# Attention and int8 layer on one core: the program's head in the order of need, and rounded tiles turned as 16-bit halves

### Which function is being tuned?

```python
qkv = x @ Wqkv + bqkv                      # 16 heads of 32
q_l, k_l = means of q and k over 64 landmarks of 32 tokens
attn1, attn2, attn3 = softmax(q k_l'), softmax(q_l k_l'), softmax(q_l k')
attn2_inv = 6 steps of an iterative pseudoinverse
out = attn1 @ (attn2_inv @ (attn3 @ v)) @ Wout + bout
x = layernorm(x + out)
q_lhs = round(x / lhs_scale); q_rhs = round(rhs / rhs_scale)   # int8, absmax / 127
x = layernorm(x + (q_lhs @ q_rhs) * lhs_scale * rhs_scale)
```

### What does the change do?

The head no longer waits for all raw data. Raw weights land in the buffers that later hold their remainders and are split in place; transfers are issued as keys' weights, two token blocks, `rhs`, and so on. The bias transfers move to ScalarE's queue. The steps that round `rhs` move from VectorE to GpSimd. The waits for copies kept in DRAM move to the first writers of the memory shared with them.

The rounding adds 1.5 * 2^23 + 0x4300, so the low 16 bits of each element are a bf16 number in one-to-one relation with the integer. `TU` turns those halves alone (every second bf16 of the tile), and `QZ` reads them as int16 and subtracts 0x4300.

```diff
-            pe.wait_ge(start_done, 1)
             pe.wait_ge(const_done, CONSTANTS)
+            pe.wait_ge(wk_lo, 1)
...
+            sp.dma_start(WKRAW[:], part(1)).then_inc(wk_in, 16)
+            load_x(0, 0)
+            load_x(0, 1)
+            sp.dma_start(RAWR[:], rhs.rearrange("(c p) n -> p c n", p=P)).then_inc(rhs_in, 16)
+            for d in range(2, 6):
                 load_x(0, d)
-            load_value_weights()
+            sp.dma_start(WVRAW[:], part(2)).then_inc(wv_in, 16)
+            load_x(0, 6)
+            load_x(0, 7)
+            sp.dma_start(WQRAW[:], part(0)).then_inc(wq_in, 16)
+            sp.dma_start(WORAW[:], wout.rearrange("(c p) n -> p c n", p=P)).then_inc(wo_in, 16)
...
             pool.wait_ge(r_max, 1)
-            nc.gpsimd.partition_all_reduce(RALL[:], RAMAX[:], P, RMAX).then_inc(r_all, 1)
+            nc.gpsimd.partition_all_reduce(RSC0[:], RAMAX[:], P, RMAX).then_inc(r_all, 1)
...
             for d in range(DUOS):
                 x_low(0, d)
+            pool.wait_ge(r_inv, 1)
+            for c in range(KC):
+                nc.gpsimd.tensor_tensor(RAWR[:, c, :], RAWR[:, c, :], RINV[:], ALU.mult).then_inc(r_scaled, 1)
+            pool.wait_ge(r_scaled, KC)
+            nc.gpsimd.tensor_scalar(RAWR[:], RAWR[:], MAGIC, None, ALU.add).then_inc(r_whole, 1)
+            pool.wait_ge(r_whole, 1)
+            nc.gpsimd.tensor_scalar(QRHS0[:], RAWR[:], -MAGIC, None, ALU.add).then_inc(r_done, 1)
...
                         for c in range(KC):
-                            mm = nc.tensor.transpose(w[:, c * P:(c + 1) * P], YB[:, s, c * P:(c + 1) * P], IDENT[:])
+                            low = YB[:, s, c * P:(c + 1) * P].bitcast(BF16).rearrange("p (k two) -> p k two", two=2)[:, :, 0]
+                            mm = nc.tensor.transpose(w[:, c * 64:(c + 1) * 64].bitcast(BF16), low, IDENT16[:])
...
-            act.wait_ge(raw_in, 96)
...
+            act.dma_start(BIAS[:], bqkv[0:2 * D].rearrange("(t p) -> p t", p=P), allow_slow_non_contiguous=True
+                          ).then_inc(bias_in, 16)
+            for h in range(2):
+                act.dma_start(VBIAS[64 * h:64 * h + 64], bqkv[2 * D:3 * D].rearrange(
+                    "(a p h d) -> h a p d", a=1, h=2, d=DH)[h].to_broadcast([64, PAIRS, DH])).then_inc(vbias_in, 16)
...
-                        nc.scalar.activation(QT[:, s, :, :], w[:].rearrange("p (c k) -> p c k", c=KC),
+                        nc.scalar.activation(QT[:, s, :, :], w[:, 0:256].bitcast(I16).rearrange("p (c k) -> p c k", c=KC),
                                              ACT.Identity, bias=MAG[:, 1:2]).then_inc(qt_done, 1)
...
+            round_weights(wk_in, WKH, WKRAW, wk_hi, 1)
+            for d in range(DUOS):
+                x_hi(0, d)
+                if d % 2 == 0 and d:
+                    c = d // 2 - 1
...
+                    k_high(0, 0, c, WORK[WORK_BANK["K", 0, c]])
+                if d == 5:
+                    round_weights(wv_in, WSH, WVRAW, w_loaded, 16)
+            k_high(0, 0, 3, WORK[WORK_BANK["K", 0, 3]])
+            round_weights(wq_in, WQH, WQRAW, wq_hi, 1)
+            round_weights(wo_in, WOH, WORAW, wo_hi, 1)
...
+            split_weights(wk_hi, 1, WKL, WKRAW, WKH, wk_lo, 1)
+            x_sums(0, 0)
+            x_sums(0, 1)
+            dve.wait_ge(rhs_in, 16)
+            nc.vector.tensor_reduce(RAMAX[:], RAWR[:].rearrange("p c n -> p n c"), X, ALU.max,
+                                    apply_absolute_value=True).then_inc(r_max, 1)
+            for d in range(2, DUOS):
+                x_sums(0, d)
+                if d % 2 == 0:
+                    k_low(0, 0, d // 2 - 1, WORK[WORK_BANK["K", 0, d // 2 - 1]])
+                if d == 4:
+                    dve.wait_ge(r_all, 1)
+                    first(nc.vector.tensor_scalar(RSC0[:], RSC0[:], 1e-12, 1.0 / 127.0, ALU.max, ALU.mult))
+                    nc.vector.reciprocal(RINV[:], RSC0[:]).then_inc(r_inv, 1)
+                if d == 5:
+                    split_weights(w_loaded, 16, WSL, WVRAW, WSH, w_loaded, 16)
+            k_low(0, 0, 3, WORK[WORK_BANK["K", 0, 3]])
+            split_weights(wq_hi, 1, WQL, WQRAW, WQH, wq_lo, 1)
+            split_weights(wo_hi, 1, WOL, WORAW, WOH, wo_lo, 1)
```

More of the change, by code:

```diff
@@ L20 @@
 BF16 = mybir.dt.bfloat16
+I16 = mybir.dt.int16
 ALU = mybir.AluOpType
@@ L38 @@
 MAGIC = 1.5 * 2.0 ** 23
+MIDDLE = 0x4300
 DUOS = N // 256
@@ L135 @@
 POOL_BATCH = 112
-CONSTANTS = 15
+CONSTANTS = 17
 class Chain:
@@ L170, in build @@
         XL = sb("XL", [P, KC, N], F32R)
-        WQH, WQL, WKH, WKL = (sb(n, [P, KC, D], F32R) for n in ("WQH", "WQL", "WKH", "WKL"))
-        WSH, WSL = (sb(n, [P, KC, D], F32R) for n in ("WSH", "WSL"))
+        WQH, WKH, WSH = (sb(n, [P, KC, D], F32R) for n in ("WQH", "WKH", "WSH"))
+        with ExitStack() as raw:
+            WQRAW, WKRAW, WVRAW = (sb(n, [P, KC, D], F32, raw) for n in ("WQRAW", "WKRAW", "WVRAW"))
+        WQL, WKL, WSL = (sb(n, [P, KC, D], F32R) for n in ("WQL", "WKL", "WSL"))
         IDENT = sb("IDENT", [P, P])
+        IDENT16 = sb("IDENT16", [P, P], BF16)
         EYE = sb("EYE", [P, LM])
@@ L196, in build @@
         with ExitStack() as start:
-            RAWW = sb("RAWW", [P, KC, 3 * D], F32, start)
-            RAWO = sb("RAWO", [P, KC, D], F32, start)
+            sb("OVER_KT_VHL", [P, 32 * 256], F32, start)
             RAWR = sb("RAWR", [P, KC, D], F32, start)
+            WOH = sb("WOH", [P, KC, D], F32R, start)
+            with ExitStack() as raw:
+                WORAW = sb("WORAW", [P, KC, D], F32, raw)
+            WOL = sb("WOL", [P, KC, D], F32R, start)
+            sb("OVER_ETB", [P, 4 * 256], F32, start)
+            QRHS0 = sb("QRHS0", [P, KC, D], BF16, start)
             RAMAX = sb("RAMAX", [P, D], F32, start)
-            RALL = sb("RALL", [P, D], F32, start)
-            RINV = sb("RINV", [P, D], F32, start)
-            QRHS0 = sb("QRHS0", [P, KC, D], BF16, start)
             RSC0 = sb("RSC0", [P, D], F32, start)
+            RINV = RAMAX
         with ExitStack() as phase1:
@@ L251, in build @@
         o_t = out.rearrange("b (t p) d -> (b t) p d", p=P)
-        raw_in, w_hi, w_lo, w_kept = (sem(n) for n in ("raw_in", "w_hi", "w_lo", "w_kept"))
-        r_max, r_all, const_done, start_done = (sem(n) for n in ("r_max", "r_all", "const_done", "start_done"))
+        rhs_in, wk_in, wv_in, wq_in, wo_in, bias_in, vbias_in = (sem(n) for n in (
+            "rhs_in", "wk_in", "wv_in", "wq_in", "wo_in", "bias_in", "vbias_in"))
+        wk_hi, wk_lo, wq_hi, wq_lo, wo_hi, wo_lo, wv_hi = (sem(n) for n in (
+            "wk_hi", "wk_lo", "wq_hi", "wq_lo", "wo_hi", "wo_lo", "wv_hi"))
+        wo_kept, wv_kept, rhs_kept = (sem(n) for n in ("wo_kept", "wv_kept", "rhs_kept"))
+        r_max, r_all, r_inv, r_scaled, r_whole, r_done, const_done = (sem(n) for n in (
+            "r_max", "r_all", "r_inv", "r_scaled", "r_whole", "r_done", "const_done"))
         x_loaded = [sem(f"x_loaded{d}") for d in range(DUOS)]
@@ L313, in _ @@
         def _(sp):
[L314 to L331, removed]
             def load_x(b, d):
@@ L383, in batch, with part @@
                     store(DUOS - 1, s)
-            for d in range(DUOS):
-                load_x(0, d)
-            load_value_weights()
+            def part(n):
+                return wqkv.rearrange("(c p) n -> p c n", p=P)[:, :, n * D:(n + 1) * D]
+            sp.dma_start(WKRAW[:], part(1)).then_inc(wk_in, 16)
[3 more added lines that the diff above has]
+            for d in range(2, 6):
+                load_x(0, d)
+            sp.dma_start(WVRAW[:], part(2)).then_inc(wv_in, 16)
[3 more added lines that the diff above has]
+            sp.dma_start(WORAW[:], wout.rearrange("(c p) n -> p c n", p=P)).then_inc(wo_in, 16)
+            sp.wait_ge(wo_lo, 1)
+            sp.dma_start(wo_d[0], WOH[:].bitcast(F32)).then_inc(wo_kept, 16)
+            sp.dma_start(wo_d[1], WOL[:].bitcast(F32)).then_inc(wo_kept, 16)
+            sp.wait_ge(r_done, 1)
+            sp.dma_start(q_d, QRHS0[:]).then_inc(rhs_kept, 16)
+            sp.dma_start(rsc_d, RSC0[:]).then_inc(rhs_kept, 16)
+            sp.wait_ge(w_loaded, 32)
+            sp.dma_start(wv_d[0], WSH[:].bitcast(F32)).then_inc(wv_kept, 16)
+            sp.dma_start(wv_d[1], WSL[:].bitcast(F32)).then_inc(wv_kept, 16)
+            sp.wait_ge(wo_kept, 32)
+            sp.wait_ge(rhs_kept, 32)
+            sp.wait_ge(wv_kept, 32)
             with sp.Fori(0, BATCH - 1) as b:
@@ L413, in _ @@
             constant(nc.gpsimd.memset(SETTLE[:], 0.0))
-            constant(nc.gpsimd.memset(MAG[:, 0:1], MAGIC))
-            constant(nc.gpsimd.memset(MAG[:, 1:2], -MAGIC))
+            constant(nc.gpsimd.memset(MAG[:, 0:1], MAGIC + MIDDLE))
+            constant(nc.gpsimd.memset(MAG[:, 1:2], float(-MIDDLE)))
+            constant(nc.gpsimd.memset(IDENT16[:], 0.0))
             pool.wait_ge(const_done, n)
```

(32 more changed lines are left out.)

### Where does the old version spend its time?

How to read it: one execution, slowest core, us unless ns; L and a number is a source line. 1 busy time by engine, 2 the same in 40 slices (tenths; PEclk the granted TensorE clock), 3 DMA queues, 4 the chain that set the end, 5 groups by cost and what they waited for, 6 DMA issues and landing times.

```text
span 3131.4 us, 68715 instructions
## 1 busy us (share of the span) xinstructions
PE 2931.9 (94%) x25793; PEld 2597.1 (83%) x25856; DVE 2220.3 (71%) x4205; ACT 1653.5 (53%) x2957; POOL 1165.9 (37%) x1644
## 2 busy tenths in 40 slices
PE   2999989999899998999989999999999999899997
PEld 2888878988789887898878887889878898788885
DVE  5558866588665886568865698556885579855786
ACT  2444665456644565445654456544565446644455
POOL 3003770047600575005840158301682026800276
PEclk9999999999999999999999999999999999999998
DMA  5001220022200221011210112101221021200111
GB/s 213 1 29 55 75 76 2 29 68 62 76 2 29 75 75 56 2 55 56 67 56 2 62 58 68 46 1 62 65 65 42 2 75 63 64 32 22 34 48 48
DMA packets 83635, 157.83 MB, mean 50 GB/s; under 512 B 8256, under 2 KB 41024, under 8 KB 78656
## 3 DMA queue, kind: packets, MB, share of 16 engines
q1 hardware_dynamic: 83264, 152.99, 14.5%
HBM read 114.43 MB, written 38.54 MB: 49 GB/s over the span
## 4 chain that ended last, share of the span: by engine, by line
PE 67%; issue 10%; POOL 9%; ACT 5%; DVE 5%; DMA 3%; SPq 1%; POOLq 0%; ACTq 0%; DVEq 0%
PE WORK L490 8%; PE WORK L492 8%; PE WORK L491 8%; PE EB L628 8%; PE EB L607 4%; PE WORK L596 4%; PE SBANK L490 3%; PE EB L490 3%; PE SBANK L491 3%; PE SBANK L492 3%; PE EB L492 2%; PE SBANK L587 2%; PE EB L491 2%; PE EB L711 2%; PE SBANK L588 2%
## 5 line engine op out<-in xcount | busy, mean ns | idle before, releaser
L304 POOL TENSOR_TENSOR TINY<-HALF 128x1 f32<-128x1 f32 x8 | 1.5, 193 | 1298.9 <-PE SBANK L588 1298.9
L467 POOL TENSOR_TENSOR PR<-PR,SM 128x1024 f32<-128x1024 f32 x128 | 242.6, 1906 | 286.4 <-DVE SM L1070 286.4
L946 DVE SCALAR_TENSOR_TENSOR KT<-WORK,BIAS,KT 64x512 fp32r<-64x512 f32 x256 | 192.0, 750 | 151.1 <-ACT KT L755 148.0
L490 PE MATMUL WORK<-WSH,XH 128*128 128x256 f32 x1024 | 293.2, 286 | 6.1 <-issue 6.0
L490 PE MATMUL SBANK<-XH,WQH 128*128 128x256 f32 x1024 | 295.0, 288 | 0.0
L1029 DVE TENSOR_TENSOR ETB<-WORK,ETB 128x512 fp32r<-128x512 f32 x256 | 174.6, 690 | 167.4 <-ACT ETB L821 165.3
L491 PE MATMUL WORK<-WSL,XH 128*128 128x256 f32 x1024 | 289.8, 283 | 0.0
L492 PE MATMUL WORK<-WSH,XL 128*128 128x256 f32 x1024 | 289.8, 283 | 0.0
L492 PE MATMUL SBANK<-XH,WQL 128*128 128x256 f32 x1024 | 289.5, 283 | 0.0
L491 PE MATMUL SBANK<-XL,WQH 128*128 128x256 f32 x1024 | 289.3, 283 | 0.0
L755 ACT ACTIVATE KT<-WORK,BIAS 64x512 fp32r<-64x512 f32 x256 | 174.9, 683 | 207.2 <-PE WORK L492 203.5
(11 more groups left out here) (174 smaller groups left out, 9294.2 us busy)
## 6 DMA issues: line engine op xcount, KB each, us to landing
XRAW<-in_turned_dram SPq DMA_DIRECT2D x64, 512.0 KB, 4.2
XR<-_attn_hidden_states_dram SPq DMA_DIRECT2D x128, 256.0 KB, 2.7
out_dram<-ZB SPq DMA_DIRECT2D x128, 256.0 KB, 2.1
WSH<-wv_split SPq DMA_DIRECT2D x8, 1024.0 KB, 5.2
WSL<-wv_split SPq DMA_DIRECT2D x8, 1024.0 KB, 7.2
WSH<-wo_split SPq DMA_DIRECT2D x8, 1024.0 KB, 4.9
WSL<-wo_split SPq DMA_DIRECT2D x8, 1024.0 KB, 7.0
QRHS<-q_kept SPq DMA_DIRECT2D x8, 512.0 KB, 5.3
```

What stands on the lines that cost most here:

```text
L467: nc.gpsimd.tensor_tensor(pr, pr, SM[:, s, :].rearrange("p (h a) -> p h a", a=1).to_broadcast([P, HEADS, LM]), ALU.mult).then_inc(b_norm, 1)
L490: nc.tensor.matmul(out_ap, lh, rh, start=start, stop=False)
L946: ins = nc.vector.scalar_tensor_tensor(KT[other, q, toks], w[r, :], BIAS[r, G + g:G + g + 1], KT[r, q, toks].bitcast(F32), ALU.add, sub)
```

### What were the times without the change?

| what | value |
|---|---|
| median of three runs | 3138.37 us |
| profiled execution | 3133.37 us |
| its span | 3131.4 us |
| TensorE matmul busy | 2931.9 us (94%) |
| VectorE, ScalarE, GpSimd busy | 71%, 53%, 37% |
| chain of waits: TensorE, issue, GpSimd | 67%, 10%, 9% |

### Faster or slower?

Run time went up by 0.84%.

The changed kernel took 3166.58 us (median of four, 3164.03 to 3169.05) against 3139.95 for the kernel before (median of four): a ratio of 1.0084, 95% interval 1.0068 to 1.0099, so about 26 us slower where 18 us faster was forecast. The profiled execution took 3164.03 us, its span 3162.2 us, and its mean granted TensorE clock was 0.970, where the profile before had 0.986.

What follows compares the result with a forecast made beforehand. The prediction took TensorE to bound the kernel as a whole, but waits to bound the head and turns. From 3138.4 us it subtracted 7 for the head and 11 for the turns: about 3120 us, range 3102 to 3134.

Steps and rivals of the forecast that it cites:

- The head, forecast 7 us earlier: Start of the kernel: landmark products of the first batch were to start near 71 us, 7 us earlier than 77.98.
- its 71 us: Forecast start of the first batch's landmark products, after adding up the head's waits; 77.98 us before the change.
- The maximum over partitions: In the head: GpSimd now does it ahead of its subtraction, which still takes 18.70 us; no size of its own.
- The bias transfers: In the head: now in ScalarE's queue ahead of the first rounding, which they can hold 7 to 12 us.
- The turn saves what was forecast: Four transposes per rounded tile, all eight batches: about 0.4 us instead of 0.63, 0.2 us less, 26 us in all.
- 11 us of it would come back: Of the 26 us saved in transposes, 11 us were counted, since TensorE often waited for the rounding ahead (81.3 us).
- The counter-case that the prediction named: Interleaved head keeps TensorE waiting until about 85 us and 16-bit halves turn no faster: 3145 us; slower given chance 0.04.

### Why was the prediction wrong?

The change made the kernel 0.84% slower, about 26 us, and both of its parts cost by themselves: with the new head alone the kernel took 3151.3 us and with the new turning alone 3153.9, against 3139.0 before, so 12 and 15 us. The main cause in the head is the interleaving of its steps: without it the full change took 0.03% more than the kernel before and not 0.84%. The main cause in the turning is TensorE's clock behind the shorter turns: with each transpose issued twice the turning's loss fell from 0.47% to 0.16%.

- **The head, forecast 7 us earlier, came 10 us later.** The prediction saw that VectorE's token sums alternate with the key remainders, so that a block waits for three engines in turn, but gave this wait no size of its own in its 71 us. VectorE and ScalarE take their steps in the program's order: a key remainder that waits for TensorE holds up the next token sum, GpSimd's next subtraction waits for that sum, and the next key for the subtraction. So the head became four rounds through four engines, their matmuls at the lower clock level for the most part (0.43 us each instead of 0.23; granted clock 0.59 from 40 to 60 us). With the token steps put ahead of the key steps again, and the two steps for `rhs` behind the second key, the landmark products of the first batch started at 61.85 instead of 88.33 us and the whole kernel fell to a ratio of 1.0003. This is the main cause of the head's loss. The rest of the new head did gain: without the interleaving the landmark products start 16 us earlier than before (61.85 against 77.98).
- **Moving the `rhs` steps to GpSimd was put at nothing.** Beside GpSimd's last step for `rhs`, VectorE's remainder of the output weights took 5.72 us, where the same operation took 2.29 us with GpSimd idle, and the landmark products had to wait until it was through. The difference, 3.4 us, is an estimate of its share in the 10 us; no run took it apart.
- **The maximum over partitions was not told apart from its surroundings.** The forecast counted it as new ahead of GpSimd's subtractions and gave it no time of its own. It stood ahead of them before as well, at 21.89 us, but there GpSimd had 24.85 us to wait for tokens anyway. In the changed kernel the tokens were there, and GpSimd was held from 17.20 to 27.24 us, though the record of the instruction itself is 1.81 us. With the maximum put behind the first two blocks the landmark products started at 81.4 us, so its place cost 7 us.
- **The bias transfers went the other way.** Counted at 7 to 12 us in ScalarE's queue, they took 0.50 and 1.92 us there, and nothing waited for them. Their long issue before (5.40 and 6.62 us), behind three large transfers on SyncE's queue, was not a property of these transfers.
- **The turn saves what was forecast, and the path does not get it.** The forecast was 0.2 us per tile; four transposes 54 ns closer together make 0.22, some 28 us in all. The failed step is the next one, that 11 us of it would come back. TensorE waited for ScalarE's rounding just ahead of the turns, and with the short turn it waited 12 us longer (93 instead of 81). That alone would make the gain small. What made it a loss is the clock: in 10 us around the last two turns of each batch it was below 1.00 in two of seven batches before and in all seven with the new turning alone (0.66 to 0.83), and over the whole program its mean fell from 0.983 to 0.974. With each short transpose issued twice, so more work, the clock there stayed at 1.00 in all seven batches, its mean was 0.983 again, and the loss shrank from 0.47% to 0.16%. Dense work of 1.39 us put elsewhere in each batch, less than half of what the doubled transposes add, left the loss at 0.49%.
- **The counter-case that the prediction named was half right.** It had TensorE waiting until 85 us in the head, close to the 88.33 measured, but all that is slower was given a chance of 0.04. Its other half, halves that turn no faster, was not what happened: they turn at twice the rate and the kernel is still slower.

These lines of two timelines show the last turns of batch 1, first in the kernel before, then in the changed one (start us, us, what, and TensorE's idle time before):

```profile
826.57 0.63 PE L703 MATMUL WORK<-IDENT,YB 128*128 128x128 f32 x4 [0.40 <-ACT YB L872]
829.53 0.63 PE L703 MATMUL WORK<-IDENT,YB 128*128 128x128 f32 x4 [2.33 <-ACT YB L872]
830.38 1.67 PE L711 MATMUL EB<-QRHS,QT 128*128 128x512 bf16 x7 [0.22 <-ACT QT L880]
```

```profile
840.88 0.38 PE L735 MATMUL WORK<-IDENT,YB 128*128 128x128 bf16 x4 [0.40 <-ACT YB L910]
843.84 0.38 PE L735 MATMUL WORK<-IDENT,YB 128*128 128x128 bf16 x4 [2.58 <-ACT YB L910]
844.87 3.00 PE L743 MATMUL EB<-QRHS,QT 128*128 128x512 bf16 x7 [0.64 <-ACT QT L918]
```

From turn to turn both take 2.96 us, because the rounding sets it: the 0.25 us saved in the turn are 0.25 us more of waiting. Then the clock falls, and seven matmuls take 3.00 instead of 1.67 us.

Left open: the 5 us by which the kernel with doubled turns is still slower than before, and what the time at which a batch begins has to do with the loss. The clock also falls more often at the start of phase 2: from 255 to 285 us it was 1.00 before and 0.94 with the short turn, issued once or twice. That stretch lies ahead of the program's first turn, so shorter turns are not its direct cause there, and no run took it apart.

### What carries over to other kernels?

An order of need for transfers is not yet an order for the engines' queues: a step that waits for a result late in the chain, put ahead of a step that feeds the chain's start, closes a ring through the engines. Work that nobody waits for belongs behind the steps that the next stage needs. Ask of a shorter instruction what ended the wait just before it; if that is another engine, the saving becomes idle time, and on TensorE more idle time can cost the clock of the matmuls that follow. Read the granted clock by stage beside every saving on TensorE.

### What did the runs show of the hardware beyond what was expected?

- **A maximum over partitions costs GpSimd more than its record.** Its record is 1.81 us, and 8.23 us without a releaser follow before the next subtraction. Where it stood behind two subtractions, GpSimd's work broke off at 16.63 us (11.97 + 4.66) and went on at 32.79: 16.2 us with both sides. The Trainium skill's page "GPSIMD Engine Reference", section "Instruction dispatch", puts the first call of a newly loaded routine at about 6 us that no instruction of the profile shows; the 6.28 us idle ahead of the maximum in that run agree with it. That the 8.07 us behind it have the same reason is not shown.
- **VectorE beside GpSimd.** In the kernel after, VectorE's remainder of the output weights ran beside GpSimd's last step for `rhs` (timeline; start us, us):

```profile
82.22 5.72 DVE L1154 TENSOR_TENSOR WOL<-WORAW,WOH 128x2048 fp32r<-128x2048 f32 x1
```

```profile
81.82 5.71 POOL L508 TENSOR_SCALAR QRHS<-RAWR 128x2048 bf16<-128x2048 f32 x1
```

  The same operation on the same shape took 2.29 us for the key weights at 8.13 us, with GpSimd idle. It ends 0.41 us behind GpSimd's step. At 55.20 us it was the other way round: VectorE's remainder of the value weights began 0.23 us ahead of a subtraction on GpSimd and took its usual 2.28 us, and the subtraction took 4.26 us in the chain instead of 2.35. The page "GPSIMD Engine Reference" of the Trainium skill, section "Key points", says that GpSimd shares its SBUF interfaces with VectorE and that instructions of VectorE with two SBUF inputs, as these, contend with it; these rows agree.
- **16-bit halves read at every second place** lost no speed that this case shows: the transposes are 55 ns apart from start to start for 128 columns, half of the 109 ns of the 32-bit form, and the matmuls on dense bf16 (line 743) 216 ns for 512 columns. A weight load takes 97 ns in the median for the turns and 98 for those matmuls.
